# A two-layer graph network: the turn between the layers and the last sums rearranged

### Which function is being tuned?

```python
# layer 0
W = jnp.einsum('rb,bio->rio', comp, basis)
H = jnp.einsum('ni,rio->nro', x, W)
agg = jax.ops.segment_sum(H[src, etypes], dst, num_segments=N_NODES)
x1 = layernorm(x + agg + x @ loop_weight + bias_param)
# layer 1
ei = jnp.concatenate([x1[src], edge_attr], axis=-1)
core = jnp.maximum(ei @ W1 + b1, 0.0) @ W2 + b2
gate = jax.nn.sigmoid(ei @ Wg + bg)
agg = jax.ops.segment_sum(gate * core, dst, num_segments=N_NODES)
y = layernorm(agg + x1) * gamma + beta
out = layernorm(x1 + y)
```

### What does the change do?

At the turn, the transpose, table and next dense product of a node tile go ahead of the group's product in TensorE's order, and the normalisation and table rows ahead of the group's weights in VectorE's. The last tile's sums are read where they lie and not from a copy. Eight matmuls whose results are not used run while that tile is normalised. The table rows are stored as 112 and 13 rows. A group's product is made with the halves inside the tiles, and waits for the last of its five gathers only ahead of the fifth tile. A sigmoid of a constant stands ahead of layer 1, and the loads of layer 1 wait for the last mixed tile.

In the output tiles, two operations of VectorE take the place of a ScalarE one and two VectorE ones. At the end the last quad's sums come after the last chunk's product; the 125th group has message and one-hot slots of its own, its sums are made already transposed, and the last output tile's sums are read in place.

```diff
-        msg = sb("msg", [P, QUAD * GROUP, D])
+        msg = sb("msg", [P, (QUAD + 1) * GROUP, D])
...
-            sp.wait_ge(staged, NT)
+            sp.wait_ge(mixed, NT)
...
-                act.dma_start(h_table[nodes(n), :], table_s[0:T, :]).then_inc(table_out, 16)
+                act.dma_start(h_table[bass.ds(n * T, EVEN), :], table_s[0:EVEN, :]).then_inc(table_out, 16)
+                act.dma_start(h_table[bass.ds(n * T + EVEN, T - EVEN), :], table_s[EVEN:T, :]).then_inc(table_out, 16)
...
-                        begin(n + 1)
+                        if not (static(n) and n == NT - 2):
+                            begin(n + 1)
...
+            act.activation(unused[:, :], zero[:, :], ACT.Sigmoid)
...
-                    act.activation(f_z[0:T, :], bank[7][0:T, D:2 * D], ACT.Identity, scale=f_rstd[0:T, 0, :],
-                                   bias=f_shift[0:T, 0, :]).then_inc(z_normed, 1)
...
-                act.wait_ge(layer1_summed, 1)
                 if windows == 1:
-                    stage_sums(NT - 1)
+                    deviation(NT - 2)
+                    keep(QUADS - 1, P)
+                    finish(NT - 2)
                     deviation(NT - 1)
-                    norms(NT - 1)
+                    finish(NT - 1)
...
                 for k in range(half * KB // 2, (half + 1) * KB // 2):
-                    last = pe.matmul(bank[0][0:T, 0:D], stage[:, k, :], basis_sb[:, k, :], start=False,
+                    sums = sumT0[:, k, nodes(n)] if in_place else stage[:, k, :]
+                    last = pe.matmul(bank[0][0:T, 0:D], sums, basis_sb[:, k, :], start=False,
                                      stop=(k == KB - 1))
...
+            def keep_warm(n):
+
+                pe.wait_ge(table_ready, n)
+                for _ in range(8):
+                    pe.matmul(bank[2][:, :], we_hi[:, 0:P], we_hi[:, :])
...
-                    for c in range(C):
-                        for j in range(GROUP):
+                    for j in range(GROUP):
+                        if j == GROUP - 1 and i is not None:
+                            pe.wait_ge(x_last[q], 16 * (i + 1))
+                        for c in range(C):
...
+                    if (n := node0_at(u, i, 4)) is not None:
+                        turn_x1(n)
+                        table(n)
+                        if not (static(n) and n == NT - 1):
+                            mix_x(n + 1)
                     if at := group0_at(u, i):
                         group(at[1], at[0], PERIOD // RING0 * i + u // RING0)
-                    for lag, work in ((0, mix_x), (1, lambda n: mix_sums(n, 0)),
-                                      (2, lambda n: mix_sums(n, 1)), (4, turn_x1), (5, table)):
-                        if (n := node0_at(u, i, lag)) is not None:
-                            work(n)
+                    if (n := node0_at(u, i, 0)) is not None and static(n) and n == 0:
+                        mix_x(n)
+                    if (n := node0_at(u, i, 1)) is not None:
+                        mix_sums(n, 0, static(n) and n == NT - 1)
+                    if (n := node0_at(u, i, 2)) is not None:
+                        mix_sums(n, 1, static(n) and n == NT - 1)
+                        if static(n) and n == NT - 1:
+                            keep_warm(n)
...
+                def sums_turned():
+
+                    pe.wait_ge(msg_ready, CHUNKS)
+                    pe.wait_ge(hot1_ready, G)
+                    for c in range(C):
+                        for j in range(GROUP):
+                            last = pe.matmul(bank[3][:, c * WIN:(c + 1) * WIN],
+                                             msg[:, QUAD * GROUP + j, c * P:(c + 1) * P], hot1[:, QUAD, j, :],
+                                             start=(j == 0 and c == 0), stop=(j == GROUP - 1), skip_group_check=True)
+                    last.then_inc(last_turned, 1)
...
-                    if windows == 1 and (at := quad_at(k, i, 2)):
+                    if windows == 1 and (at := quad_at(k, i, 4 if static(i) and i == QUADS else 2)):
                         s, groups = at
-                        pe.wait_ge(msg_ready, PER * s + chunk_of(groups * GROUP - 1) + 1)
-                        sums(s, groups, lambda four: GROUP * four, QUAD * s + groups)
+                        if groups == QUAD:
+                            pe.wait_ge(msg_ready, PER * (s + 1))
+                            sums(s, groups, lambda four: GROUP * four, QUAD * (s + 1))
+                    if windows == 1 and static(i) and i == QUADS and k == 3:
+                        sums_turned()
...
-                    turn_sums(NT - 1)
+                    turn_sums(NT - 1, True)
...
+                        if (n := node0_at(u, i, 4)) is not None:
+                            norm0(n)
+                        if (n := node0_at(u, i, 5)) is not None:
+                            table(n)
                         if at := group0_at(u, i):
                             g, q = at
                             comp_of_edges(g)
...
+            def centre(beat):
+
+                if not (static(beat) and beat == 0):
+                    dve.wait_ge(out_normed, beat)
+                dve.scalar_tensor_tensor(out=f_z[0:T, :], in0=bank[7][0:T, D:2 * D], scalar=f_mv[0:T, 0, 0:1],
+                                         in1=gamma_bc[0:T, :], op0=ALU.subtract, op1=ALU.mult).then_inc(centred, 1)
...
+                dve.scalar_tensor_tensor(out=f_z[0:T, :], in0=f_z[0:T, :], scalar=f_rstd[0:T, 0, :],
+                                         in1=f_xb[0:T, bass.ds(beat, 1), :].rearrange("p o d -> p (o d)"),
+                                         op0=ALU.mult, op1=ALU.add).then_inc(r_ready, 1)
...
+                def add_last(base):
+
+                    dve.wait_ge(last_turned, 1)
+                    dve.wait_ge(sum1_added, G - 1)
+                    to = sumT1[:, :, bass.ds(base, WIN)]
+                    dve.tensor_tensor(to, to, bank[3][:, 0:C * WIN].rearrange("p (c w) -> p c w", c=C),
+                                      ALU.add).then_inc(sum1_added, 1)
...
                 if windows == 1:
+                    scale(NT - 2)
+                    centre(NT - 2)
                     add_residual(NT - 2)
                     variance_of_residual(NT - 2)
+                    bases[:] = bases_of(QUADS - 1, QUAD)
+                    for four in range(QUAD):
+                        add(QUADS - 1, four, bases[four], QUAD * (QUADS - 1) + four)
+                    add_last(base_of(G - 1))
                     whole(NT - 1)
```

More of the change, by code:

```diff
@@ L23 @@
 NODE_TILE = 125
+EVEN = 112
 EPS = 1e-5
@@ L112, in build @@
         eps = sb("eps", [P, 1])
+        unused = sb("unused", [P, 1])
         ctx0 = ExitStack()
@@ L168, in build @@
         x_in = [sem(f"x_in{q}") for q in range(RING0)]
+        x_last = [sem(f"x_last{q}") for q in range(RING0)]
         x_used = sem("x_used")
@@ L191, in build @@
             sem("layer1_summed"))
+        last_turned = sem("last_turned")
         xb_in = sem("xb_in")
-        sum_staged, sum_turned, z_normed, gammas_in, r_ready = (
-            sem(s) for s in ("sum_staged", "sum_turned", "z_normed", "gammas_in", "r_ready"))
+        sum_staged, sum_turned, centred, r_ready = (
+            sem(s) for s in ("sum_staged", "sum_turned", "centred", "r_ready"))
         fstats_ready, fvar_ready = ([sem(f"{s}{h}") for h in range(2)] for s in ("fstats_ready", "fvar_ready"))
@@ L339, in msg_slots, with msgs_of @@
         def msg_slots(u, ten):
-            return slice(ten * WIDE, ten * WIDE + width_of(u))
+            first = QUAD * GROUP if static(u) and u >= PER * QUADS else 0
+            return slice(first + ten * WIDE, first + ten * WIDE + width_of(u))
+        def msgs_of(g, own):
+            return GROUP * (QUAD if static(g) and g == G - 1 else own)
         def row_count(ten, it):
@@ L373, in load_src0 @@
                 if not (static(g) and g < RING0):
-                    sp.wait_ge(x_in[q], 16 * GROUP * i)
+                    sp.wait_ge(x_in[q], 16 * (GROUP - 1) * i)
+                    settle(sp)
+                    sp.wait_ge(x_last[q], 16 * i)
                 sp.dma_start(src_slot[:, q, :], src[g, :, :]).then_inc(src0_in[q], 16)
@@ L611, in deviation, with finish @@
                                bias=eps[0:T, 0:1]).then_inc(fstd_ready, 1)
[L613 to L623, removed]
-                    act.activation(f_z[0:T, :], bank[7][0:T, D:2 * D], ACT.Identity, scale=f_rstd[0:T, 0, :],
-                                   bias=f_shift[0:T, 0, :]).then_inc(z_normed, 1)
-                if not (static(beat) and beat == 0):
-                    act.wait_ge(out_normed, beat)
-                    act.dma_start(out[nodes(beat - 1), :], f_out[0:T, :]).then_inc(out_done, 16)
+            def finish(beat):
+                if static(beat) and beat == 0:
+                    return
+                act.wait_ge(fshift_ready, beat)
+                if not (static(beat) and beat == 1):
```

(125 more changed lines are left out.)

29 lines of the change are left out of this document (15 added, 14 removed).

### What does the profiler show before the change?

One profiled execution on the slowest core, in us unless ns is written; L12 is line 12 of the kernel. 1 busy time (PEld: TensorE's weight loads), 2 busy tenths in 40 slices (PEclk: granted clock), 3 DMA queues, 4 the chain that ended last, 5 costly groups with the idle time before them and its releaser, 6 DMA issues.

```text
span 1792.3 us, 39797 instructions
## 1 busy us (share of the span) xinstructions
PE 1526.0 (85%) x12004; PEld 1405.5 (78%) x12004; DVE 1317.5 (74%) x2875; ACT 758.8 (42%) x1307; POOL 1233.5 (69%) x1257
## 2 busy tenths in 40 slices
PE   4677677768758776777999999999999999999996
PEld 3666566667757766665999999999999999999995
DVE  7567566666666656654788878888888888888886
ACT  3000000000000000001666766667878787878785
POOL 7777777777777777772776666666666666666661
PEclk9788889888888889888999999999999999999998
DMA  6555555555555555554888888787888877777782
GB/s 187 150 167 168 162 167 171 164 161 169 171 155 172 167 158 162 164 161 141 253 263 243 246 249 242 244 248 236 243 244 242 243 242 237 235 237 239 238 241 57
DMA packets 191168, 360.08 MB, mean 201 GB/s; under 512 B 70209, under 2 KB 88590, under 8 KB 191090
## 3 DMA queue, kind: packets, MB, share of 16 engines
q0 software_dynamic: 80000, 245.84, 46.7%
q1 hardware_dynamic: 94664, 97.52, 17.5%
q10 hardware_dynamic: 16426, 15.82, 3.0%
HBM read 316.30 MB, written 42.75 MB: 200 GB/s over the span
## 4 chain that ended last, share of the span: by engine, by line
PE 35%; POOL 29%; issue 17%; DVE 10%; ACT 4%; DVEq 3%; DMA 2%; POOLq 0%; SPq 0%; ACTq 0%
POOL x_rows L463 28%; PE bank L919 5%; PE bank L921 5%; PE bank L920 5%; PE bank L887 5%; PE bank L905 5%; PE bank L859 3%; DVE msg L1293 2%; DVE h_lo L1315 2%; DVEq L1256 2%; PE bank L893 2%; PE bank L894 2%; DVE edge_r L1215 1%; ACT L653 1%; PE bank L780 1%
## 5 line engine op out<-in xcount | busy, mean ns | idle before, releaser
L478 POOL DMA_INDIRECT rows<-node_table,src_slot x625 | 609.4, 975 | 329.1 <-issue 160.1
L463 POOL DMA_INDIRECT x_rows<-in_x,src_slot x625 | 621.2, 994 | 193.3 <-issue 188.9
L780 PE MATMUL bank<-whot,x_rows 128*128 128x128 f32 x2500 | 384.4, 321 | 211.8 <-DMA x_rows<-in_x,src_slot 177.5
L780 PEld LDWEIGHTS bank<-whot,x_rows 128*128 128x128 f32 x2500 | 362.9, 232 | 230.1 <-issue 145.8
L919 PE MATMUL bank<-w_hi,h_hi 128*128 128x256 f32 x1250 | 348.9, 279 | 6.8 <-ACT bank L658 6.8
L921 PE MATMUL bank<-w_hi,h_lo 128*128 128x256 f32 x1250 | 347.2, 278 | 0.0
L920 PE MATMUL bank<-w_lo,h_hi 128*128 128x256 f32 x1250 | 346.8, 277 | 0.0
L644 ACT ACTIVATE h_hi<-bank 128x512 fp32r<-128x512 f32 x313 | 186.2, 595 | 158.8 <-PE bank L905 157.1
L919 PEld LDWEIGHTS bank<-w_hi,h_hi 128*128 128x128 f32 x1250 | 234.6, 188 | 10.0 <-issue 9.9
L1293 DVE TENSOR_TENSOR msg<-rows,bank 128x512 f32<-128x512 f32 x313 | 212.4, 679 | 39.7 <-PE bank L859 35.7
L1315 DVE SCALAR_TENSOR_TENSOR h_lo<-bank,h_hi 128x512 fp32r<-128x512 f32 x313 | 214.6, 686 | 36.6 <-ACT h_hi L644 34.1
(11 more groups left out here) (107 smaller groups left out, 2253.6 us busy)
## 6 DMA issues: line engine op xcount, KB each, us to landing
edge_gates<-z_s SPq DMA_DIRECT2D x124, 256.0 KB, 2.6
z_s<-edge_gates SPq DMA_DIRECT2D x124, 256.0 KB
edge_f<-in_edge_T SPq DMA_DIRECT2D x125, 160.0 KB
x_rows<-in_x,src_slot POOLq DMA_INDIRECT x625
rows<-node_table,src_slot POOLq DMA_INDIRECT x625, 4.3
e_f<-in_edge_spilled_T SPq DMA_DIRECT2D x124, 64.0 KB
node_table<-table_s ACTq DMA_DIRECT2D x20, 250.0 KB
src_slot<-in_src SPq DMA_DIRECT2D x250, 2.5 KB, 4.0
```

Of the source, the lines that this page charges most:

```text
L463: pool.indirect_dma_start(out=x_rows[:, q * GROUP + j, :], out_offset=None, in_=x, in_offset=bass.IndirectOffsetOnAxis(ap=src_slot[:, q, j ...
L478: pool.indirect_dma_start(out=rows[:, at, :], out_offset=None, in_=h_table, in_offset=bass.IndirectOffsetOnAxis(ap=src_slot[:, four, j:j + ...
L780: last = pe.matmul(bank[5 + slot][:, c * NB * WIN:(c + 1) * NB * WIN], x_rows[:, q * GROUP + j, c * P:(c + 1) * P], whot[:, slot, j, :, :] ...
```

### How fast was the old version?

| | us |
|---|---|
| median of three runs | 1790.33 |
| lowest and highest | 1788.42, 1793.42 |
| profiled execution, its own time | 1794.09 |
| profiled execution, span of the trace | 1792.3 |

### What was predicted before the run?

It took TensorE to bound layer 1 and the steps between the layers to run without overlap. Savings of 5.2 us there and 2.5 at the end, 7.7 in all, take 1790.3 to about 1782.6 us; 8 in 10 between 1778 and 1787.5.

### Did it help?

New time over old: 1.002, so close to no change.

The changed kernel takes 1796.38 us (median), the kernel before 1791.25 in the same series: the ratio is 1.002, with a 95% interval of 1.0011 to 1.003. The change makes the kernel a little slower.

The account below looks back on a forecast made before the run.

Parts of the forecast that it names:

- the turn: Between layer 0 and layer 1, where nothing overlaps: store, table product and earlier product of the sums together save 5.2 us.
- the end: After layer 1's body: activation-table reloads, copy and turn of the last sums leave the path, 2.9 us, counted as 2.5.
- stays as it is: Layer 1's body: no change in time, despite less work for ScalarE and VectorE in 20 beats.
- The last table product behind the fillers: Between the layers: filler matmuls during the normalisation shorten layer 0's last table product by about 1.4 us, from 3.43.
- The start of the product of the sums: Between the layers: other tile's table and dense product go ahead of the last group's product, the copy goes; 0.8 us.
- TensorE's total stays: Between the layers: reordering delays the last group's product and leaves TensorE's total unchanged, so only 0.8 us was counted.
- The store: Last table rows of layer 0: pieces of 112 and 13 rows land in near 2.9 us, not 5.89; 3 us less.
- The 2.6 us of another store in layer 0: Comparison for the store estimate: 256 KB from 128 partitions land in 2.6 us, against 5.89 for 250 KB from 125.
- this longer chain: At the end: a longer chain of additions gives some of the 2.9 us back, leaving 2.5.
- The rival named in the forecast: Between the layers: late group product, fillers blocking the transpose, store no sooner; only the end gains. Within 0.3%: chance 0.28.
- its third part: Last store of layer 0: the 13 rows land no sooner than the 125 did, so the store gains nothing.
- Its time of 1789 us: Whole kernel: time forecast if the work between the layers gains nothing and only the end's gain remains.

### Why was the prediction wrong?

The forecast was 7.7 us faster (5.2 at the turn, 2.5 at the end, nothing in the body of layer 1); the kernel became 0.2% slower.

**The main cause: the change moved the tiles.** The step that failed is that layer 1's body "stays as it is". The loop's work ahead of the beats did stay, but a larger one-hot tile, a new 4-byte tile and the new place of `z_s` moved all that lies behind them, `edge_r`, `h_hi` and `h_lo` among them, against the weights `w2` and `we`, which kept their places. With that the float32r matmuls of the second product (`h` times `w2`) follow each other at 117.8 ns instead of 115.2. There are 120 of them in ten chunks, which makes 0.31 us. Ten chunks take 29.31 us instead of 29.01 ahead of the beats and 30.03 instead of 29.80 with them, and the body is 8.0 us longer (0.23 + 3.51 + 4.23 in its three stretches), more than the turn gained. It is shown from both sides: the changed kernel with every old tile back at its old address has a body of 28.98 and 29.73 us and takes 0.9944 (0.9927 to 0.9962) of the time before, and the kernel before with 32 unused bytes in front of those tiles, the program unchanged, is slower by a ratio of 1.0038 (1.0015 to 1.0061). The larger one-hot tile and `z_s` add 640 and 8192 bytes, multiples of 128, and the 4-byte tile takes 32; with that tile alone widened to take 128 bytes the changed kernel has a body of 28.99 and 29.71 us. So of the three the 4-byte tile made the difference.

With the tiles back at their old addresses the change gains 8.4 us by the medians (1784.23 against 1792.59), near the 7.7 that were forecast, but not by the forecast's terms: in the one execution profiled there, the stretch from layer 0's last gather to chunk 0 is 5.9 us shorter (29.62 against 35.56), chunks 0 to 310 take 2.5 us less (909.37 against 911.86), and the end gains nothing (27.89 against 27.79). What shortened the body there was not tried.

The pace goes with the distance between the moved tiles and the weights modulo 128 bytes: over seven placements a remainder of 64 gave 115.1 to 115.2 ns, 96 gave 117.0 to 117.8 and 0 gave 118.9 to 120.0, and two of these placements were forecast from the others. Why it does so stays open. All moved tiles shifted together, so the runs do not tell which of them counts, nor whether the distance counts or the moved address itself, and a remainder of 32 was not run. The Trainium skill, "TensorE: Matmul & The Clock Gate", Step-by-step: what each phase is for, has the moving operand and the weight load on two independent read ports, the one taking nothing from the other. By that alone a shift would cost nothing. Here it cost 2.6 ns a matmul between 64 and 96, and the measurement decides; that the two reads collide is not shown by it.

**The turn: the size was right, the terms were not.** Predicted 5.2 us; the first gather of layer 1 went out 5.5 us earlier (846.97 to 841.47), 6.5 less behind layer 0's last gather. That the sum came out is luck: one term was 3 us too small and another 2.5 too large.
- The last table product behind the fillers, the eight unused matmuls: forecast 1.4 us, measured 1.43 (3.43 to 2.00). TensorE's granted clock was 1.00 (2.4 GHz) there; before, behind 2.1 us without a matmul, it was 0.50 (1.2 GHz) from 835.6 to 839.0.
- The start of the product of the sums: forecast 0.8 us earlier, measured 3.84 (829.63 to 825.79). The claim that TensorE's total stays was the wrong step: before, it stood idle for 1.97 us ahead of the last group's product, waiting for VectorE's weights, and then ran it in 3.70 us at a granted clock of 0.50 (1.2 GHz, from 821.95 to 825.30). Now a node tile's transpose, table and dense product run there, while the last rows are still on their way, and the group's product behind them takes 2.40 us at 1.00 (2.4 GHz). The product of the sums itself takes 0.26 us longer than before (3.73 and 3.47).
- The store: forecast 3 us less, measured 0.5 (5.89 to 5.39, from the issue of its first piece to the landing of all rows). The 2.6 us of another store in layer 0 was the wrong measure. In the trace's packet records the 125 packets of 2 KB took 841.20 to 844.72 before and 836.97 to 839.71 after, 0.8 us less; what lies between issue and first packet and behind the last one did not shrink (2.4 us before, 2.7 after). In four more executions with the rows stored in two pieces it took 3.79 to 5.51 us from first issue to landing, with packets of 1.35 us at the least; the kernel before took 5.49 to 5.91 in three. Loads of layer 1 are issued shortly ahead of the store in both kernels (the last one 0.4 us before it in the kernel before, 0.1 in the changed one); whether these slow it was not tried. The Trainium skill, "DMA: Bandwidth & Descriptors", Why a DMA increments its semaphore by 16 and not by 1, gives a transfer the largest number of engines up to 16 that divides its outer size, so 5 for 125 rows and 16 for 112. The shorter packet time agrees in direction; the number of engines is shown by no run here.
- 1.1 us went again between the first gather and chunk 0 (5.66 us before, 6.77 after).

**The end: the mechanism was right and was given back.** Forecast 2.5 us less; from chunk 310 to the end it takes 27.76 us, before 27.79. What was to leave the path left it: the last chunk's second product starts 3.4 us sooner behind chunk 310 (7.14, before 10.50). But the quad's sums now stand behind that product, and the register loads of the window bases, 1.89 and 0.62 us, lie between the residual and the sums. With these loads put into VectorE's wait for the last but one output tile, the stretch behind the product fell from 20.6 to 18.07 us in the one execution taken, and chunk 310 to the end from 27.76 to 25.24, so that they alone are worth the 2.5 us. The forecast put only 0.4 us on this longer chain; that is the step that failed here.

**The rival named in the forecast** (late group product, fillers in the way, no gain from the store) does not explain the result: the last group's product ended 7.1 us behind the issue of layer 0's last gather, before 7.6, and the transpose of the last node tile followed 0.06 us behind the normalised tile. Only its third part came near, with 0.5 us from the store. Its time of 1789 us does not follow from its own terms either: if the end's 2.5 us remained, 1787.8 would be left.

### What carries over to other kernels?

Check what a change does to the addresses of the tiles that the busiest engine reads: a 4-byte tile can move everything behind it, and in this kernel, whose second layer TensorE bounds, a shift by 32 bytes more than a multiple of 128 cost more than the reordering gained. Put new tiles behind all others, or read the spacing of the matmuls in an unchanged loop before and after. When work is moved to the end of a chain, move its register loads ahead with it.

### What did the runs show of the hardware?

- The spacing of the 256-column float32r matmuls of the second product went with the tiles' places modulo 128 bytes: 115.1 to 115.2 ns at a remainder of 64, 117.0 to 117.8 at 96, 118.9 to 120.0 at 0, all at a granted clock of 1.00. The transposes of the gathered float32 rows kept 110.4 and 110.6 ns before and after.
- Busy share does not show it: before and after the change TensorE was busy for 267.3 and 267.6 of 270 us, with 2468 and 2445 matmuls.
